# Two-layer decoder on one core: earlier loads in the projections, another order in the recurrence, gate products two units ahead in a drain

### What does this kernel compute?

```python
# L0_attn: gated recurrence, weights mixed per batch
x = inputs * rsqrt(mean(inputs * inputs, -1) + EPS) * norm_weight
hidden, gate = split(einsum('bsd,bkd->bsk', x, W_hg))
h = exp(log_h)               # a linear recurrence along s, by sigmoids of gate
out = einsum('bsk,bok->bso', h, W_out) + inputs
x = _layernorm(x + out)
# L0_xattn: q from x, k and v from the context
qh, kh, vh = (_split_heads(y @ W.T + b) for ...)
...
# L0_ffn: a fallback path for every row, used where an expert is full
fh = _rms(x, f_norm)
fout = gelu(fh @ fWg) * (fh @ fWu) @ fWd + x
```

### What was edited?

Three things are reordered; no instruction is added or left out. In the projections rows and context of batch b + 2 are asked for before the store of batch b (before: of batch b + 1, and contexts ahead of rows). In the recurrence the rows of batch 1 are turned ahead of the loop, and VectorE normalises batch b + 2 at the start of a batch. In the drain the gate products stand two units ahead of the down product, and ScalarE's gelu one unit ahead of the fallback's copy.

```diff
             for b in range(B):
-                if b >= 1 and b + 1 < B:
-                    context(b + 1)
-                    rows(b + 1)
+                if b + 2 < B:
+                    rows(b + 2)
+                    context(b + 2)
                 store(b)
...
+            turned(1)
             for b in range(B):
                 sigmoids(b)
-                if b + 1 < B:
+                if 1 <= b < B - 1:
                     turned(b + 1)
...
             for b in range(B + 1):
+                if b + 2 < B:
+                    normalize(b + 2)
                 if b < B:
                     largest(b)
...
                 if b >= 1:
                     variance(b - 1)
-                if b + 2 < B:
-                    normalize(b + 2)
                 if b >= 1:
                     finish(b - 1)
...
+            turn(1)
             for b in range(B):
                 gate(b)
-                if b + 1 < B:
+                if 1 <= b < B - 1:
                     turn(b + 1)
                 if b >= 1:
                     output(b - 1)
...
             turned_output(2 * B - 1)
+            gated(2)
             fallback(1)
-            gated(2)
...
             softmax(B - 1)
+            gated(3)
             for c in range(3, B):
-                gated(c)
+                if c + 1 < B:
+                    gated(c + 1)
                 fallback(c)
...
             positions(B - 2)
-            down(1)
             output(B - 1, 0, ps_m)
             output(B - 1, 1, ps_v)
             gates(2)
+            down(1)
+            gates(3)
             turn_rows(B - 1, 0, ps_x)
             turn_rows(B - 1, 1, ps_x7)
-            down(2)
             logits(B - 1, 0, turned[1], ps_p)
             logits(B - 1, 1, turned[2], ps_p[:, 2:, :])
-            gates(3)
+            down(2)
+            gates(4)
             positions(B - 1)
-            down(3)
-            for c in range(4, B):
-                gates(c)
+            for c in range(3, B):
+                if c + 2 < B:
+                    gates(c + 2)
                 down(c)
```

### What does the profiler show before the change?

How to read it: one execution, slowest core, us unless ns; L and a number is a source line. 1 busy time by engine, 2 the same in 40 slices (tenths; PEclk the granted TensorE clock), 3 DMA queues, 4 the chain that set the end, 5 groups by cost and what they waited for, 6 DMA issues and landing times. The chain is left out here.

```text
span 2055.5 us, 26201 instructions
## 1 busy us (share of the span) xinstructions
PE 1844.1 (90%) x8441; PEld 1084.2 (53%) x8441; DVE 1249.7 (61%) x2929; ACT 976.9 (48%) x2532; POOL 615.1 (30%) x795
## 2 busy tenths in 40 slices
PE   7897667889898888988879999999789999999997
PEld 5554344455445444445445556565455566556553
DVE  2584336888899899998611211221567667765655
ACT  4334349998898998989222111111232223222210
POOL 2000006555566666766430001000433213301100
PEclk9998878999999999999989999999899999999999
DMA  5245642122131222311762343431411201100000
GB/s 205 93 150 184 200 154 66 46 63 73 37 104 60 80 78 56 100 60 49 235 198 81 122 134 123 148 108 62 154 57 37 66 21 47 47 11 16 11 11 21
DMA packets 163800, 183.24 MB, mean 89 GB/s; under 512 B 19380, under 2 KB 143531, under 8 KB 162640
## 3 DMA queue, kind: packets, MB, share of 16 engines
q1 hardware_dynamic: 157520, 165.39, 25.4%
q0 software_dynamic: 6144, 16.18, 2.5%
HBM read 118.95 MB, written 63.18 MB: 89 GB/s over the span
## 5 line engine op out<-in xcount | busy, mean ns | idle before, releaser
L905 POOL TENSOR_SCALAR xa_probs<-xa_probs,xa_small 128x512 f32<-128x512 f32 x512 | 344.8, 690 | 245.2 <-DVE xa_small L1060 245.2
L971 ACT ACTIVATE xa_probs<-xa_ps_s,xa_small 128x512 f32<-128x512 f32 x512 | 358.8, 734 | 40.2 <-DVE xa_small L1066 36.3
L1066 DVE TENSOR_REDUCE xa_small<-xa_ps_s 128x2 f32<-128x1024 f32 x256 | 309.1, 1208 | 43.7 <-PE xa_ps_s L1337 43.6
L1350 PE MATMUL xa_ps_t<-xa_ident,xa_probs 128*128 128x128 f32 x2048 | 309.9, 285 | 17.1 <-DVE early L736 7.1
L1350 PEld LDWEIGHTS xa_ps_t<-xa_ident,xa_probs 128*128 128x128 f32 x2048 | 231.2, 143 | 152.8 <-ACT early L738 43.8
L2404 PE MATMUL ta_ps_e<-late,ta_x5T 128*128 128x512 f32 x512 | 244.7, 614 | 1.8 <-DVE ta_acc L2154 1.7
L1337 PE MATMUL xa_ps_s<-xa_k,xa_q 96*128 96x512 bf16 x496 | 153.1, 391 | 53.2 <-ACT xa_probs L971 51.4
L2154 DVE SCALAR_TENSOR_TENSOR ta_acc<-ta_ps_e,ta_gate,ta_acc 128x256 f32<-128x256 f32 x256 | 123.5, 482 | 102.9 <-PE ta_ps_e L2404 96.5
L1600 ACT ACTIVATE ex_hid<-ex_ps_g 128x512 f32<-128x512 f32 x64 | 38.2, 597 | 275.9 <-PE ex_ps_u L1697 273.0
L1651 DVE TENSOR_TENSOR ex_hid<-ex_hid,ex_ps_u 128x512 f32<-128x512 f32 x64 | 44.0, 687 | 186.0 <-ACT ex_hid L1600 183.3
L2404 PEld LDWEIGHTS ta_ps_e<-late,ta_x5T 128*128 128x128 f32 x512 | 99.0, 198 | 103.9 <-issue 88.5
(11 more groups left out here) (355 smaller groups left out, 3043.0 us busy)
## 6 DMA issues: line engine op xcount, KB each, us to landing
scratch_qk_parts<-front_w_all SPq DMA_DIRECT2D x16, 768.0 KB, 5.6
xa_q<-scratch_qk_parts SPq DMA_DIRECT2D x186, 64.0 KB
xa_k<-scratch_qk_parts SPq DMA_DIRECT2D x186, 64.0 KB
scratch_buf<-late SPq DMA_DIRECT2D x8, 1024.0 KB, 5.0
early<-in_L_ffn_Wg SPq DMA_DIRECT2D x16, 512.0 KB
early<-in_L_ffn_Wu SPq DMA_DIRECT2D x16, 512.0 KB
early<-in_L_ffn_Wd SPq DMA_DIRECT2D x16, 512.0 KB
ex_xs<-scratch_buf SPq DMA_DIRECT2D x16, 512.0 KB, 5.2
```

The lines of the kernel that those rows point to most:

```text
L905: ins = pool.tensor_scalar(probs[n % NP][:, t, :], probs[n % NP][:, t, :], rinv[n % 2][:, t:t + 1], 1.0, ALU.mult, ALU.mult)
L971: ins = act.activation(probs[n % NP][:, t, :], ps_s[j][:, t % 2, :], ACT.Exp, bias=nmax[n % 2][:, t:t + 1], accum_out=rsum[n % 2][:, t:t + 1])
L1066: dve.tensor_reduce(nmax[n % 2][:, 2 * j:2 * j + 2], ps_s[j][:, :, :], AX.X, ALU.max, negate=True).then_inc(max_up, 1)
L1350: ins = pe.transpose(ps_t[t % 2][:, i * P:(i + 1) * P], probs[m % NP][:, i, t * P:(t + 1) * P], ident[:, :])
```

### How long did it take before?

| | before |
|---|---|
| time, median of 3 (lowest to highest) | 2052.47 us (2051.48 to 2060.23) |
| the profiled execution: time, span, granted clock | 2057.51 us, 2055.5 us, 0.962 |
| busy: TensorE, VectorE, ScalarE, GpSimd | 1844.1, 1249.7, 976.9, 615.1 us |

### What was predicted before the run?

TensorE bounds the recurrence nearly without gaps, late row loads the projections, and TensorE's waits for a unit's own product add to the drain. Gains of 4 + 39 + 5 = 48 us take 2052.5 to 2005 us, range 1994 to 2022.

### Faster or slower?

Faster: a run takes 2.6% less time than it did.

| | before | changed |
|---|---|---|
| time, median (lowest to highest) | 2052.89 us (2051.48 to 2060.23) | 1999.51 us (1997.99 to 2000.05) |
| changed to before | | 0.9738, 95% interval 0.9718 to 0.9758 |
| the profiled execution: time, span, granted clock | 2057.51 us, 2055.5 us, 0.962 | 1999.51 us, 1997.6 us, 0.970 |

What follows compares the result with a forecast made beforehand.

Steps and rivals of the forecast that it cites:

- The projections, forecast 39 us: Projection stretch: asking for rows two batches ahead ends six waits of 35.8 us and raises the 0.87 clock; 39 us counted.
- capped the gain at 46 us: Projections: at most some 46 us could go, from the waits for rows and the higher granted clock.
- stores and two buffers: Projections: DMA busy 0.57 of 131 us, 75 us no load order removes; two store buffers free just in time.
- two things a load sat behind: Projections: each load of rows sits behind VectorE's last split and a store, being asked for after the previous batch's store.
- a whole batch: Projections: asking for rows two batches ahead gives the loads a whole batch of time.
- The recurrence, forecast 4 us: Recurrence: normalising first removes TensorE's 0.86 us wait at the turning; 0.7 us counted for six batches, 4 us.
- VectorE as the next limit: Recurrence: VectorE has its own work in a batch, so 0.7 us is counted of the 0.86 us wait.
- The drain, forecast 5 us: Drain: TensorE's 1.41 us waits for the unit's own product, four units and a few gaps, 8 us; 5 counted.
- the last loads and stores: Drain: its last loads and stores follow each other in one queue, so 5 us of the 8 us is counted.
- The two small parts: Recurrence and drain: forecast gains of 4 us and 5 us.
- The strongest way to a slower kernel: DMA already sets projections' period; normalising before the maximum freeing accumulators costs 1.14 us in six batches: 2061 us, slower 0.02.

### Why was the prediction right, and where its sizes were off?

The main cause of the measured 53.4 us is that in the projections the queue asks for rows and contexts earlier, ahead of the store. With this edit alone in the kernel before the time fell from 2054.1 to 2005.2 us, and the stretch from the first turning of stored rows to attention's first product fell from 154.9 to 107.1 us, as in the changed kernel (107.2).

**The projections, forecast 39 us, measured 47.7.** The mechanism was as forecast: TensorE had stood for stored rows in six waits, 35.8 us, and its products ran at the lower clock behind five of them. Both losses came back in full. The waits went to zero, and TensorE's busy time in the stretch fell from 105.6 to 93.7 us with the granted clock up from 0.87 to 0.97; 35.8 + 11.9 makes the 47.7. The term was mis-sized in its deduction: the forecast capped the gain at 46 us and took 7 off, as stores and two buffers could become the next limit. They did not. The DMA engines' share rose from 0.57 to 0.80, and TensorE still did one batch per 11.2 us without a wait of a product for rows or contexts; two of the six loads of rows came just in time (the weight loads of those turnings waited up to 0.8 us). The share says how much is moved, not who is waited for; no wait for a store stood in the trace before. The Trainium skill (TensorE: Matmul & The Clock Gate, section HAM oscillation) describes the same pair of losses, a kernel that waits for a load in each tile and then begins the next one at the lower clock. This trace agrees for four of the six waits: the turning (the transpose on TensorE) behind them took 1.97 us against 1.04 in the flow, near the ratio of the two levels, 1.2 and 2.4 GHz. Behind the waits of 3.59 and 3.81 us it took 1.10 and 1.09 us.

**Why the rows came late.** The prediction named two things a load sat behind, VectorE's last split and the store, and said that it would be given a whole batch. With the loads placed behind the split but in front of the store, the waits fell from 35.8 to 6.5 us and the stretch to 114.7 us. So the place behind the store explains 40.1 us, and the further lead 7.6; a whole batch was not needed for most of the gain. A load of rows with the store ahead of it was used 7.95 us after it was asked for, without the store 5.9. And the rows were not all of it: with the rows moved and the contexts asked for one batch ahead as before, behind the store and now also behind the moved rows, TensorE waited 10.8 us for contexts and the kernel took 2009.5 us. The prediction counted waits for rows alone, since the trace showed no wait for a context; the rows' wait came first and left the context time to land.

**The recurrence, forecast 4 us, measured 7.4.** The wait before a turning, 0.86 us a batch, went as forecast, though it had stood in five batches and not six (4.3 us). A batch took 11.38 us on average (five batches, 74.18 to 131.08 us) against 12.28, 0.9 us less, where the forecast kept 0.2 for VectorE as the next limit. VectorE did become nearly as long as TensorE, by a step that the forecast did not name: normalising had filled its wait for GpSimd, and where it stands now VectorE waits 1.12 us for GpSimd in each batch, and only in every other one 0.34 us for TensorE. The rest, some 3 us, the forecast left out: the start up to the second gate product became 1.5 us shorter, and the second batch 1.4 us, since its product of 6.55 us, largely at the lower clock, took 5.12. In the profiles of three further kernels with the new recurrence this product took 3.67 us, and the part was worth 9.4 to 9.6 us.

**The drain, forecast 5 us, measured 5.2.** The forecast took this from TensorE's waits for a unit's own product on VectorE: 8 us, less 3 for the last loads and stores. These waits fell from 8.7 us to one of 3.0, and 1.78 us for the last rows and 1.27 us twice for ScalarE's copies came in. On balance that is 1.3 us. The rest of the 5.2 is 2.0 us less in TensorE's products, with the granted clock up from 0.93 to 0.95, and 1.8 us less in its other waits. So the size was met partly by luck.

**The two small parts by the times.** The stretches above put them at 12.6 us, the forecast at 9, and the times at less. With the loads at their old place and the other two parts kept, the kernel was 7.5 us faster than before (2046.6 against 2054.1 us, 2 to 10 us by the interval). With the loads moved in both, they took the time from 2005.2 to 1999.5 us, 5.7 us. Part of the rest is the stretch from the experts' stage to the end, 2.4 to 2.7 us longer than before in the profiles of these two kernels; where the remainder goes is open. So the 48 us of the forecast's sum came near the 53.4 partly by luck too: the loads gave 48.9 us by the times where it had 39, and the small parts less than its 9.

**The strongest way to a slower kernel**, DMA as the limit of the projections and normalising in front of the maximum, did not come: no product of TensorE waited for a DMA there any more, and the product that the maximum holds up stood twice in the recurrence, for 0.17 us each (the trace names no releaser for it).

### What carries over to other kernels?

In a queue that issues in program order a load asked for behind a store waits for what the store waits for, for the store's issue (here 3.7 us), and longer for its own landing (here 7.95 us against 5.9). Look in the queue's own timeline for what stands ahead of the load that ends the wait, and move all loads of the same step together, since a wait can hide another one behind it. When TensorE waits for loads, add to the waits what its clock loses behind them; here it was a third again (11.9 on 35.8 us). When work is moved to end one wait, look which wait it had been filling: here normalising had filled 1.12 us a batch.

### What did the runs show of the hardware?

The same command takes SyncE longer to issue behind other transfers: 0.37 and 0.42 us for context and rows with the loads placed in front of the store, 1.36 and 1.23 us behind it in the kernel before, and the store of the values behind two loads and the other store took 2.94 us against 1.10. It is not the store alone: in the changed kernel a context right behind a load of rows took 1.41 us. These times also hold back the next command of the queue.

Not each wait cost the clock, and its length alone does not tell. With the loads in front of the store the turnings behind waits of 0.47 and 2.23 us took 1.09 us; with the contexts late, the products behind waits of 2.45 and 4.19 us took 5.40 and 5.30 us against 3.60. In the kernel before, the turnings behind waits of 3.59 and 3.81 us took 1.10 and 1.09 us; the values' product after the first took 3.62 us as in the flow, after the second 5.30.
